# The front of the attention stage is worked beside the last unit of the Mamba layers, in one block of instructions

## Chip, core and metric

One core of a Trainium2 chip runs the whole program in one launch. The metric is the device time in microseconds (us), the median of several executions. All data are float32.

## What is computed

The input `x` is (4, 512, 256): 4 batches, 512 positions, 256 channels. The context is (4, 64, 192). Two parts follow each other.

```python
# part 1: 4 Mamba layers on 64 + 512 positions
p = silu(ctx @ pre_w1) @ pre_w2
h = concat([p, x], axis=1)
for l in range(4):
    h = h + mamba_block(rmsnorm(h, norm_w[l]), ...)
x = rmsnorm(h, final_norm_w)[:, 64:, :]
# inside mamba_block, for 512 channels x 16 states:
#   dA = exp(dt * A);  dBu = dt * B * xi;  s = dA * s + dBu;  y = sum_n C_n * s_n
#   y = (y + xi * D) * silu(z);  return y @ out_proj.T

# part 2: cross attention of 16 heads of 16 channels, and an MLP
xn = layernorm(x, ln1);  yn = layernorm(ctx, ln2)
q = xn @ Wq;  k, v = split(yn @ Wkv)
x = x + softmax(q k^T / 4) v @ Wproj + bproj
x = x + gelu(layernorm(x, ln3) @ W1 + b1) @ W2 + b2
```

## The kernel before

Channels lie on the 128 partitions, positions along the free dimension. The program has two blocks of instructions, one after the other, with all engines meeting in between.

**The layers.** Work goes by 16 units (4 layers by 4 batches); `LAST`, the last one, is unit 15. A unit has 32 steps `s`: a step is one state `n` of one group `g` of two channel tiles. In each step:
- ScalarE computes `dA` (`decay`, L655, two activations). It runs `LEAD` = 3 steps ahead, and `dA` and `st` have 4 slots each.
- VectorE multiplies `u` (in PSUM) by the row B (L813), then scans (L823) into `st`. It waits for the `dA` of the step, and for `y_mm` and `tail_sum` of four steps earlier, which say that the slot is free.
- GpSimd multiplies `st` by the row C (L375, two instructions), then adds the last 64 positions of the step before to `y_tail` (L341).
- TensorE adds the first 512 positions of the step before into PSUM by a matmul with the identity (`state_sum`, L467).

Twice in a unit, `u` is copied into PSUM: at s = 15 and s = 31, 1024 columns by ScalarE (`copy_u`, L665) and 128 by VectorE (L794). The multiply of the next step waits for both. At s = 17 and at s = 1 of the next unit VectorE gates the sum with `silu(z)` (`gate`, L800).

Beside these steps each unit makes the front of the next (norm, projections, convolution, softplus) in a fixed plan by step: `PLAN` for TensorE and the ScalarE copies, `after_step` for ScalarE, and conditions on `s` in the GpSimd loop (TensorTensor instructions of 128x1152: `tail_times_w` L351, `plus_relu` L357, `scaled_input` L364, `norm`, `residual` L327). The output projection of unit i - 1 (chunks `op` 0 to 3, L457, eight matmul records each) lies at s = 2, 3, 16, 17 of unit i. The last unit has no next one, so its steps hold only `op` of unit 14, the rest of its own softplus at s = 2, 4 and 7, and `residual` at s = 19. After its last step come its gate, the four `op` chunks of unit 15 and the residual add.

**The attention.** The second block allocates its own buffers, loads context, weights and constants, and makes a front: layer norm of the context, keys and values (`keys`, `values`, the block forms `kblk` and `vblk`), then the final norm, the first layer norm and the queries of batch 0 (`ms`, `mean1`, `var1`, `query`). Then a loop over 4 batches: in batch b four tiles of scores and softmax (`scores`, `softmax_shift`, `exps`, `normalise`, `turn`), heads and projection, while the front of batch b + 1 and the MLP of batch b - 1 are put in between, in an order written out by hand for each engine. In batch 0 there is no MLP in between.

Order on TensorE at the head of the loop, for batch 0: `scores(0)`, `ms(1)`, `scores(1)`, `scores(2)`, `mean1(1)`, `turn(0)`, `scores(3)`, `turn(1)`, ...

Of the kernel before, what the change touches and what calls it, by code (L numbers as in the profile page):

```python
# [4 lines left out]

F32 = mybir.dt.float32
# [4 lines left out]
P = 128  # L11
# [42 lines left out]
def mamba_xattn_kernel(nc, xT, ctxT, pre_w1, pre_w2, norm_w, in_w, conv_w, conv_b, x_w, dt_w, dt_b,  # L54
                       a_log, d_skip, out_w, fin_w, ln1, ln2, ln3, wq, wkv, wproj, bproj, w1, b1, w2, b2,
                       outT):
    with ExitStack() as top:
        def sb(name, shape, dt=F32, ctx=top):
            return ctx.enter_context(nc.sbuf_tensor(name, shape, dt))

        def sem(name):
            return top.enter_context(nc.semaphore(name))

        h = sb("h", [P, KD, B, T])
        ones = sb("ones", [P, P])
        ident = sb("ident", [P, P])
        mamba_layers(nc, top, h, ones, ident, xT, ctxT, pre_w1, pre_w2, norm_w, in_w, conv_w, conv_b,
                     x_w, dt_w, dt_b, a_log, d_skip, out_w)
        attention_block(nc, top, h, ones, ident, ctxT, fin_w, ln1, ln2, ln3, wq, wkv, wproj, bproj,
                        w1, b1, w2, b2, outT)  # L70


def mamba_layers(nc, top, h, ones, ident, xT, ctxT, pre_w1, pre_w2, norm_w, in_w, conv_w, conv_b,
# [5 lines left out]
    with ExitStack() as ctx:  # L79
        def sb(name, shape, dt=F32):  # L80
            return ctx.enter_context(nc.sbuf_tensor(name, shape, dt))

        def sem(name):
            return top.enter_context(nc.semaphore(name))

        w_in = sb("w_in", [P, KD, 2 * DI])
        w_out = sb("w_out", [P, ET, D])
        w_x = sb("w_x", [P, ET, NX])
        w_dt = sb("w_dt", [NX, DI])
        conv_diag = sb("conv_diag", [P, ET * TAPS, P])  # L90
# [24 lines left out]
        xraw = wexp
        sq = xn[:]
        opo = ser[:, 0:KD, :]
        cst = sb("cst", [P, 4])
        eps, ln_c, sq_c, ex_c = (cst[:, j:j + 1] for j in range(4))
        dA = [sb(f"dA{p}", [P, GT, T]) for p in range(SLOTS)]  # L120
        st = [sb(f"st{p}", [P, GT, T]) for p in range(SLOTS)]
        Bs = sb("Bs", [P, ROWS, T])
        Cs = sb("Cs", [P, ROWS, T])
        rows = nc.dram_tensor("bc_rows", (2, 2 * NS, T), F32, kind="Internal").ap()

        ps = ctx.enter_context(nc.psum_tensor("ps", [P, 8 * BANK], F32))
        y_ps = ps[:, 0:GT * MAIN]
        pj_ps = ps[:, 2 * BANK:2 * BANK + HALF]
        dbu = ps[:, 3 * BANK:3 * BANK + GW]
        u_ps = ps[:, 8 * BANK - GW:8 * BANK]  # L130
        by_tile = lambda ap: ap.rearrange("p (e t) -> p e t", e=GT)

        flat0 = st[0][:].rearrange("p e t -> p (e t)")
        flat1 = st[1][:].rearrange("p e t -> p (e t)")
        pw1 = flat0[0:PC, 0:KC * D].rearrange("p (k d) -> p k d", k=KC)
        pw2 = flat0[:, 512:512 + KD * D].rearrange("p (k d) -> p k d", k=KD)
        cT = flat1[0:PC, 0:KC * B * PRE].rearrange("p (k t) -> p k t", k=KC)
        p1 = flat1[:, 512:512 + KD * B * PRE].rearrange("p (k t) -> p k t", k=KD)
# [12 lines left out]
        pre_mm = sem("pre_mm")
        pre_act = sem("pre_act")
        h_pre = sem("h_pre")
        a_exp = sem("a_exp")
        conv_step = sem("conv_step")
        conv_first_ok = sem("conv_first_ok")
        nega_cur = sem("nega_cur")
        par_cur = sem("par_cur")
        cd_ok = sem("cd_ok")
        sd_ok = sem("sd_ok")  # L160
        squares = sem("squares")
        ss_mm = sem("ss_mm")
        ln_ms = sem("ln_ms")
        rstd_ok = sem("rstd_ok")
        xn_ok = sem("xn_ok")
        xi_mm = sem("xi_mm")
        xraw_ok = sem("xraw_ok")
        cv_mm = sem("cv_mm")
        cv_out = sem("cv_out")
        xc_ok = sem("xc_ok")  # L170
        z_mm = sem("z_mm")
        z_out = sem("z_out")
        sz_ok = sem("sz_ok")
        xp_mm = sem("xp_mm")
        xdbl_ok = sem("xdbl_ok")
        rows_out = sem("rows_out")
        dt_mm = sem("dt_mm")
        dtx_ok = sem("dtx_ok")
        sp_step = [sem(f"sp_step{g}") for g in range(2)]
        sp_act = sem("sp_act")  # L180
        sp_mul = sem("sp_mul")
        sp_ok = sem("sp_ok")
        u_ok = sem("u_ok")
        u_cp = sem("u_cp")
        u_tail = sem("u_tail")
        tail_ok = sem("tail_ok")
        tail_sum = sem("tail_sum")
        tail_gated = sem("tail_gated")
        b_in = [sem(f"b_in{j}") for j in range(PAIRS_AHEAD)]
        c_in = [sem(f"c_in{j}") for j in range(PAIRS_AHEAD)]  # L190
        dA_ok = sem("dA_ok")
        dbu_ok = sem("dbu_ok")
        scanned = sem("scanned")
        c_mul = sem("c_mul")
        y_mm = sem("y_mm")
        skip_mm = sem("skip_mm")
        gated = sem("gated")
        op_mm = sem("op_mm")
        op_out = sem("op_out")
        res_ok = sem("res_ok")  # L200

        PLAN = {0: (("ss", 0), ("ss", 1)), 2: (("op", 0),), 3: (("op", 1),),
                4: (("xi", 0), ("xi", 1)), 5: (("xi", 2), ("xi", 3)),
                **{6 + c: (("cv", c),) for c in range(ET)},
                10: (("xi", 4), ("xi", 5)), 11: (("xi", 6), ("xi", 7)),
                **{8 + c: (("cv", c),) for c in range(ET, 2 * ET)},
                16: (("op", 2),), 17: (("op", 3),), 18: (("xp", 0), ("xp", 1)),
                **{20 + c: (("dt", 2 * c), ("dt", 2 * c + 1)) for c in range(ET)},
                **{23 + c: (("z", c),) for c in range(1, 2 * ET)}, 19: (("z", 0),)}
        FIRST = [(kind, c) for kind, n in (("ss", 2), ("xi", 2 * ET), ("cv", ET), ("z", 2 * ET), ("xp", 2),  # L210
                                           ("dt", 2 * ET)) for c in range(n)]

        KINDS = {"ss": (ss_mm, ln_ms, 2), "xi": (xi_mm, xraw_ok, 2 * ET), "cv": (cv_mm, cv_out, 2 * ET),
                 "z": (z_mm, z_out, 2 * ET), "xp": (xp_mm, xdbl_ok, 2), "dt": (dt_mm, dtx_ok, 2 * ET),
                 "op": (op_mm, op_out, 2 * KD)}

        hs = lambda half: slice(HALF * half, HALF * half + HALF)
        grp = lambda g: slice(GT * g, GT * g + GT)
        early = lambda i, n: isinstance(i, int) and i < n

        def chunks(i, s, ahead):
            return [m for m in PLAN.get(s, ()) if (not early(i, 1) if m[0] == "op" else ahead)]

# [7 lines left out]
        def of_unit(i, m):  # L231
            return i - 1 if m[0] == "op" else i + 1
# [1329 lines left out]
```

## Time and profile before

| | |
|---|---|
| median of 3 runs | 2578.85 us (2578.63 to 2578.89) |
| profiled execution, its own time | 2578.72 us |
| its span | 2577.0 us |
| mean granted TensorE clock | 0.945 of full speed |
| last scan of the layers starts | 2247.23 us |
| first instruction of the attention block | 2268.97 us |
| first scores of batch 0 start | 2306.30 us |

The span is the time from the first to the last instruction of the profiled execution; the time of the execution lies 1.72 us above it. A row of a timeline gives start, duration, engine, line, operation and tiles; in brackets stands the idle time of the engine ahead of it and what ended it. Matmuls of float32 show as two records for each matmul in the code.

### The profile page before, as it was taken

How to read it: one execution, taken by the hardware profiler on the slowest of the kernel's cores; microseconds unless marked ns; L12 is line 12 of the kernel's file. 1: busy time of each engine (PE TensorE's matmuls, PEld its weight loads, DVE VectorE, ACT ScalarE, POOL GpSimd, SP SyncE). 2: the span in 40 equal slices, each digit the busy share in tenths (PEclk: the TensorE clock that was granted, in tenths of full speed). 3: DMA queues.
4: the chain of work that ended last, by engine and by line, in shares of the span. 5: the costliest groups of instructions: out<-in, count | busy, mean ns of one | idle time of the engine just before them, and what ended most of it. 6: DMA issues, size and time to landing. Idle time of an engine off the chain costs nothing. (4 is left out here: it accounts for less than half of the span.)

```text
span 2577.0 us, 21854 instructions
## 1 busy us (share of the span) xinstructions
PE 2195.4 (85%) x6128; PEld 1097.9 (43%) x6128; DVE 2207.2 (86%) x1285; ACT 1622.6 (63%) x2644; POOL 1960.3 (76%) x1705
## 2 busy tenths in 40 slices
PE   7688889898989898989888888989898977667888
PEld 4344444444535353535344444444353533233433
DVE  1899999999999999999999999999999999825552
ACT  5777675858585767676767667675858573223432
POOL 0689898989898998989898989898989898700000
PEclk9799999998999898989999999999999998878999
DMA  3333433443343434433434334434334344110000
GB/s 98 145 146 136 149 130 121 173 148 132 144 147 141 144 139 153 152 130 138 157 138 144 133 120 175 149 129 156 129 139 147 138 148 142 69 51 0 9 9 17
DMA packets 89018, 319.69 MB, mean 124 GB/s; under 512 B 14720, under 2 KB 19264, under 8 KB 88896
## 3 DMA queue, kind: packets, MB, share of 16 engines
q1 hardware_dynamic: 86256, 318.23, 34.4%
q8 instruction: 49, 0.80, 0.1%
q14 instruction: 73, 0.60, 0.1%
q10 hardware_dynamic: 2640, 0.06, 0.1%
HBM read 314.97 MB, written 3.28 MB: 123 GB/s over the span
## 5 line engine op out<-in xcount | busy, mean ns | idle before, releaser
L375 POOL TENSOR_TENSOR st<-st,Cs 128x576 f32<-128x576 f32 x1024 | 1419.4, 1409 | 249.3 <-DVE st L823 249.0
L823 DVE TENSOR_TENSOR_SCAN st<-dA,ps 128x1152 f32<-128x1152 f32 x512 | 1307.1, 2553 | 49.6 <-POOL y_tail L341 3.5
L467 PE MATMUL ps<-st,ident 128*128 128x512 f32 x2048 | 1109.1, 645 | 186.3 <-POOL st L375 104.8
L655 ACT ACTIVATE dA<-dt,nega 128x575 f32<-128x575 f32 x1024 | 765.0, 766 | 94.7 <-DVE st L823 93.2
L813 DVE TENSOR_TENSOR ps<-ps,Bs 128x1152 f32<-128x1152 f32 x512 | 699.4, 1366 | 53.2 <-ACT ps L665 2.2
L467 PEld LDWEIGHTS ps<-st,ident 128*128 128x128 f32 x2048 | 370.7, 198 | 617.1 <-POOL st L375 364.6
L457 PE MATMUL ps<-xn,w_in 128*128 128x288 f32 x1024 | 308.7, 428 | 20.6 <-ACT sz L558 13.4
L457 PEld LDWEIGHTS ps<-xn,w_in 128*128 128x128 f32 x1024 | 198.6, 198 | 186.7 <-ACT wexp L558 51.9
L425 PE MATMUL ps<-wexp,conv_diag 128*128 128x288 f32 x992 | 259.8, 405 | 0.0
L341 POOL TENSOR_TENSOR y_tail<-y_tail,st 128x128 f32<-128x128 f32 x512 | 234.6, 458 | 0.1
L425 PEld LDWEIGHTS ps<-wexp,conv_diag 128*128 128x128 f32 x992 | 188.1, 190 | 97.0 <-issue 43.1
L558 ACT ACTIVATE xc<-ps,par 128x288 f32<-128x288 f32 x124 | 61.8, 499 | 195.0 <-PE ps L425 195.0
L457 PE MATMUL ps<-sz,w_out 128*128 128x288 f32 x512 | 135.0, 407 | 2.9 <-ACT ser L558 1.5
L457 PE MATMUL ps<-rstd,w_dt 16*128 16x288 f32 x256 | 98.6, 469 | 40.1 <-ACT wexp L558 39.3
L558 ACT ACTIVATE wexp<-ps 128x288 f32<-128x288 f32 x128 | 52.5, 410 | 117.4 <-PE ps L457 117.4
L457 PEld LDWEIGHTS ps<-sz,w_out 128*128 128x128 f32 x512 | 96.9, 190 | 53.9 <-issue 30.9
L457 PE MATMUL ps<-xn,ones 128*128 128x288 f32 x128 | 50.1, 528 | 61.1 <-ACT xn L573 60.5
L457 PEld LDWEIGHTS ps<-rstd,w_dt 16*128 16x128 f32 x256 | 39.2, 189 | 138.1 <-ACT wexp L558 125.1
L558 ACT ACTIVATE rstd<-ps 48x288 f32<-48x288 f32 x32 | 12.8, 403 | 122.1 <-PE ps L457 122.1
L351 POOL TENSOR_TENSOR ser<-wexp,ser 128x1152 f32<-128x1152 f32 x31 | 81.7, 2637 | 7.4 <-ACT ser L639 7.4
L357 POOL TENSOR_TENSOR dt<-dt,ser 128x1152 f32<-128x1152 f32 x31 | 81.7, 2637 | 0.0
L364 POOL TENSOR_TENSOR u<-dt,xc 128x1152 f32<-128x1152 f32 x31 | 81.6, 2632 | 0.0
(132 smaller groups left out, 1764.5 us busy)
## 6 DMA issues: line engine op xcount, KB each, us to landing
Bs<-bc_rows SPq DMA_DIRECT2D x256, 576.0 KB, 4.3
Cs<-bc_rows SPq DMA_DIRECT2D x256, 576.0 KB, 3.6
w_in<-in_w_dram SPq DMA_DIRECT2D x4, 1024.0 KB, 5.0
w_out<-out_w_dram SPq DMA_DIRECT2D x4, 512.0 KB, 4.2
w_s<-w_dram SPq DMA_DIRECT2D x2, 1024.0 KB, 8.6
outT_dram<-res SPq DMA_DIRECT2D x8, 256.0 KB, 2.0
h<-xT_dram SPq DMA_DIRECT2D x2, 768.0 KB, 9.8
bc_rows<-rstd SPq DMA_DIRECT2D x16, 72.0 KB, 1.6
```

Source lines behind the costliest of these rows:

```text
L341: nc.gpsimd.tensor_tensor(y, y, st[s % SLOTS][:, :, MAIN:T], ALU.add).then_inc(tail_sum, 1)
L351: nc.gpsimd.tensor_tensor(ser[:, grp(g), :], wexp[:, grp(g), :], ser[:, grp(g), :], ALU.mult).then_inc(sp_mul, 1)
L357: nc.gpsimd.tensor_tensor(d, d, ser[:, grp(g), :], ALU.add).then_inc(sp_ok, 1)
L364: nc.gpsimd.tensor_tensor(u[:, grp(g), :], dt[p][:, grp(g), :], xc[p][:, grp(g), :], ALU.mult).then_inc(u_ok, 1)
L375: nc.gpsimd.tensor_tensor(t[:, e, :], t[:, e, :], Cs[:, s % ROWS, :], ALU.mult).then_inc(c_mul, 1)
L425: mm = nc.tensor.matmul(o[:, cut:HALF], conv_diag[:, et * TAPS + TAPS - 1 - j, :], xraw[:, et, lo + cut - j:lo + HALF - j], start=j == 0, ...
L457: mm = nc.tensor.matmul(o, lhsT, rhs, start=n == 0, stop=n == len(pairs) - 1)
L467: mm = nc.tensor.matmul(y_ps[:, lo:lo + MAIN], ident[:], st[s % SLOTS][:, e, 0:MAIN], start=n == 0, stop=n == NS - 1)
L558: nc.scalar.activation(dst, src, func, bias=bias).then_inc(KINDS[kind][1], 1)
L655: a = nc.scalar.activation(dA[s % SLOTS][:, e, 1:T], dt[p][:, et, 1:T], ACT.Exp, scale=nega[:, et * NS + n:et * NS + n + 1])
L813: nc.vector.tensor_tensor(by_tile(dbu), by_tile(u_ps), row, ALU.mult).then_inc(dbu_ok, 1)
L823: nc.vector.tensor_tensor_scan(st[s % SLOTS][:].rearrange("p e t -> p (e t)"), dA[s % SLOTS][:].rearrange("p e t -> p (e t)"), dbu, 0.0, A ...
```

## The change

- Both parts are in one block. Each engine's program of the layers calls a function `beside(s)` of the attention in each step of the last unit, and the rest follows behind the last unit.
- The attention has no buffers of its own. Its front lies in buffers of the layers that the last unit does not use (`w_in`, `conv_diag`, `xc0`, `dt0`, `xn`, `wexp`, `sz0`, the second half of `ser`), everything that is written behind the last unit in `arena`, one tensor into which the steps' buffers are now cut. The PSUM banks are parts of the layers' `ps`: the front uses bank 2 alone (`pf`).
- What VectorE did in the front, GpSimd does now, and since these instructions read SBUF only, ScalarE copies each mean and the keys there first (`ctx_mean_out`, `keys_out`, `mean1_copy`). The multiply by weight and by 1/rms of VectorE becomes two ScalarE copies with scale (`weighted`) and one GpSimd multiply.
- `op` of unit 14 goes to s = 2 to 5 of the last unit. The four `op` chunks of unit 15 (`last_output`) go behind `scores(0, 0)` and behind `scores(0, 1)`, two each, in banks 0 and 1.
- Context, parameters and `wq`, `wkv`, `wproj` are loaded ahead of the fetch of rows for s = 8 and 9 of the last unit (11 transfers); `w1` and `w2` behind its last gate.

The statements that were in the two blocks and stay as they were are left out below, and changes of indentation too.

```diff
+        block = top.enter_context(nc.Block())
...
+    LAST = {2 + c: (("op", c),) for c in range(2 * KD)}
     def chunks(i, s, ahead):
-            return [m for m in PLAN.get(s, ()) if (not early(i, 1) if m[0] == "op" else ahead)]
+        if not ahead:
+            return list(LAST.get(s, ()))
+        return [m for m in PLAN.get(s, ()) if not (m[0] == "op" and early(i, 1))]
...
 # SyncE, in layer(l, starts, ends), ahead of fetch(i, p, m)
+                    if ends and b == B - 1 and m == 4:
+                        beside()
...
 # SyncE, attention
+        def beside():
+            sp.wait_ge(lay.z_mm, 2 * ET * UNITS)
+            sp.wait_ge(lay.skip_mm, 2 * LAST)
+            sp.wait_ge(lay.tail_ok, LAST)
+            sp.wait_ge(lay.u_ok, 2 * LAST)
...
+        def rest():
+            sp.wait_ge(lay.gated, 2 * UNITS)
+            sp.wait_ge(lay.tail_gated, 2 * UNITS)
+            for t, src in ((w1_s, w1), (w2_s, w2)):
+                sp.dma_start(t, src.rearrange("(k p) e -> p k e", p=P)).then_inc(mlp_w_in, 16)
...
 # GpSimd: mask() holds the memsets of ones_c, eps, vblk and kmask and the four selects
+        def ctx_centre():
+            pool.wait_ge(c_mean_out, 1)
+            nc.gpsimd.tensor_tensor(cT, cT, cq[:, 0, :].unsqueeze(1).broadcast_to([PC, KC, CT]), ...
+        def ctx_scale():
+            pool.wait_ge(c_rs, 3)
+            nc.gpsimd.tensor_tensor(cT, cT, cq, ALU.mult).then_inc(c_scaled, 1)
+        def key_blocks(g):
+            pool.wait_ge(kT_ok, 1)
+            nc.gpsimd.tensor_tensor(kblk[:, g], keys, kmask..., ALU.mult).then_inc(kblk_ok, 1)
+        def scale1_first():
+            pool.wait_ge(rw1_ok, 1)
+            nc.gpsimd.tensor_tensor(x1[0], x1[0], h[:, :, 0, PRE:T], ALU.mult).then_inc(x1_ok, 1)
+        def centre1_first():
+            pool.wait_ge(mean1_out, 1)
+            nc.gpsimd.tensor_tensor(xmf, x1[0], rsf.unsqueeze(1)..., ALU.subtract).then_inc(xm1_ok, 1)
+        def scale2_first():
+            pool.wait_ge(rw2_ok, 1)
+            nc.gpsimd.tensor_tensor(xn, xn, xmf, ALU.mult).then_inc(xs1_ok, 1)
+        # s: 4 mask, 8 ctx_centre, 12 ctx_scale, 15 key_blocks(0), 17 key_blocks(1),
+        #    20 scale1_first, 23 centre1_first, 26 scale2_first
...
 # TensorE; each at the end of its step
+        # s: 7 ctx_mean, 10 ctx_var, 14 keys, 15 values, 18 ms(0), 21 mean1(0), 25 var1(0),
+        #    28 query(0, 0), 29 query(0, 1)
         def rest():
             for b in range(B):
                 scores(b, 0)
+                if not behind:
+                    last_output(0)
+                    last_output(1)
                 if ahead:
                     ms(b + 1)
...
                 scores(b, 1)
+                if not behind:
+                    last_output(2)
+                    last_output(3)
...
 # ScalarE; each at the end of its step
+        def keys_out():
+            act.wait_ge(k_mm, G)
+            nc.scalar.activation(kT, pf.rearrange("p (g t) -> p g t", g=G), ACT.Copy).then_inc(kT_ok, 1)
+        # s: 7 ctx_mean_out, 8 square1(0), 9 ctx_square, 10 ctx_rstd, 13 ctx_shift, 14 keys_out,
+        #    15 values_out, 18 rstd1_first, 21 mean1_copy, 24 square2(0), 25 rstd2_first,
+        #    27 shift1_first, 28 query_out(0, 0), 29 query_out(0, 1) and square1(1)
```

The lists in comments stand for the chains of `if s == ...: ...` in the three `beside(s)`.

## Rows read from the trace of the kernel before

**Rows 1.** The page, busy time, share of the span and instructions of each engine.

```profile
PE 2195.4 (85%) x6128; PEld 1097.9 (43%) x6128; DVE 2207.2 (86%) x1285; ACT 1622.6 (63%) x2644; POOL 1960.3 (76%) x1705
```

**Rows 2.** The page, costliest groups: busy us, mean ns | idle before, releaser.

```profile
L823 DVE TENSOR_TENSOR_SCAN st<-dA,ps 128x1152 f32<-128x1152 f32 x512 | 1307.1, 2553 | 49.6 <-POOL y_tail L341 3.5
```

**Rows 3.** Timeline of all engines in the last unit, steps 12 to 16.

```profile
2167.96 2.55 DVE L823 TENSOR_TENSOR_SCAN st<-dA,ps 128x1152 f32<-128x1152 f32 x1
...
2174.77 2.77 POOL L375 TENSOR_TENSOR st<-st,Cs 128x576 f32<-128x576 f32 x2 [0.93 <-DVE st L823]
...
2177.50 0.45 POOL L341 TENSOR_TENSOR y_tail<-y_tail,st 128x128 f32<-128x128 f32 x1
...
2178.78 0.78 ACT L655 ACTIVATE dA<-dt,nega 128x575 f32<-128x575 f32 x1 [2.67 <-DVE st L823]
2178.85 1.37 DVE L813 TENSOR_TENSOR ps<-ps,Bs 128x1152 f32<-128x1152 f32 x1
...
2180.31 1.03 ACT L665 ACTIVATE ps<-u 128x1024 f32<-128x1024 f32 x1 [0.75 <-DVE ps L813]
...
2180.52 2.55 DVE L823 TENSOR_TENSOR_SCAN st<-dA,ps 128x1152 f32<-128x1152 f32 x1
...
2183.16 1.37 DVE L813 TENSOR_TENSOR ps<-ps,Bs 128x1152 f32<-128x1152 f32 x1
```

**Rows 4.** Timelines of DVE and POOL in the last unit, steps 4 to 10.

```profile
2139.16 2.55 DVE L823 TENSOR_TENSOR_SCAN st<-dA,ps 128x1152 f32<-128x1152 f32 x1
...
2141.52 2.64 POOL L357 TENSOR_TENSOR dt<-dt,ser 128x1152 f32<-128x1152 f32 x1
2144.10 2.78 POOL L375 TENSOR_TENSOR st<-st,Cs 128x576 f32<-128x576 f32 x2
...
2156.09 2.77 POOL L375 TENSOR_TENSOR st<-st,Cs 128x576 f32<-128x576 f32 x2
...
2162.43 2.77 POOL L375 TENSOR_TENSOR st<-st,Cs 128x576 f32<-128x576 f32 x2
```

**Rows 5.** Timeline of all engines, end of the layers and front of the attention.

```profile
2251.38 2.49 PE L467 MATMUL ps<-st,ident 128*128 128x512 f32 x4 [0.33 <-POOL st L375]
...
2253.91 1.22 DVE L800 TENSOR_TENSOR sz<-ps,sz 128x1024 f32<-128x1024 f32 x1 [4.12 <-PE ps L467]
...
2255.23 2.18 PE L457 MATMUL ps<-sz,w_out 128*128 128x288 f32 x8 [1.36 <-DVE sz L800]
...
2271.57 0.41 POOL L1012 TENSOR_SCALAR_AFFINE_SELECT kmask<-kmask 64x256 f32<-64x256 f32 x1
...
2273.31 0.43 SPq L994 DMA_DIRECT2D wq_s<-wq_dram  x1
...
2283.09 0.91 ACT L1312 ACTIVATE cT_l<-cT_l,ln_s 96x256 f32<-96x256 f32 x2 [1.53 <-DVE cT_l L1459]
...
2285.88 1.91 PE L1039 MATMUL mj<-cT_l,wkv_s 96*128 96x256 f32 x8
...
2287.72 3.33 PE L1049 MATMUL po<-wkv_s,cT_l 96*64 96x128 f32 x32
```

**Rows 6.** Timeline of PE at the head of batch 0.

```profile
2306.30 2.08 PE L1086 MATMUL sc<-kblk,qT 64*128 64x256 f32 x8 [0.78 <-ACT qT L1260]
2308.31 2.71 PE L1019 MATMUL pf<-sqf,ones 128*128 128x512 f32 x4
...
2316.30 1.79 PE L1086 MATMUL sc<-kblk,qT 64*128 64x256 f32 x8 [4.21 <-DVE ex L1404]
```

**Rows 7.** Stretches: from:to, length, busy us by engine, granted clock, DMA share, GB/s.

```profile
2292.00:2308.00 16.00, 10.22 (x19) 3.75 (x17) 1.42 (x2) 5.08 (x8) 0.00 (x0) 0.63 0.00 0
2308.00:2324.00 16.00, 10.41 (x40) 5.41 (x40) 11.99 (x12) 4.34 (x5) 0.00 (x0) 0.84 0.00 1
...
2404.00:2420.00 16.00, 14.31 (x39) 5.48 (x38) 2.25 (x3) 5.39 (x6) 0.00 (x0) 1.00 0.04 16
```

**Rows 8.** The page, DMA issues: KB each, median us from issue to landing.

```profile
w_s<-w_dram SPq DMA_DIRECT2D x2, 1024.0 KB, 8.6
```

More of the change, by code:

```diff
@@ L508, in _ @@
-            pe.wait_ge(zeroed, 9)
-            pe.wait_ge(consts, 2)
-            for n, m in enumerate(FIRST):
-                chunk(-1, 1, m, (-1, FIRST[n - 4]) if n >= 4 else None)
-            over_units(unit)
-            end = (UNITS - 1) % 2
-            for e in range(GT):
-                state_sum(UNITS - 1, end, STEPS - 1, e)
-            for c in range(2 * KD):
-                chunk(UNITS, 1 - end, ("op", c), (UNITS, ("op", c - 1)) if c else (UNITS - 1, ("op", 2 * KD - 1)))
+            beside, rest = attention.tensor(pe)
@@ L595, in skip_tails, with _ @@
-            def skip_tails(k, p):
-                if not early(k, 2):
-                    act.wait_ge(tail_gated, 2 * (k - 1))
-                for et in range(ET):
-                    a = nc.scalar.activation(y_tail[p][:, et, :], xc[p][:, et, MAIN:T], ACT.Copy, scale=dsk(et))
-                a.then_inc(tail_ok, 1)
-            def skip_diagonals(k):
+            beside, rest = attention.scalar(act)
+            layers.scalar(act, beside)
+            rest()
+        @block.vector
+        def _(dve):
+            layers.vector(dve)
+            attention.vector(dve)
@@ new lines, in unit @@
+        def unit(i, p, ahead):
+            q = 1 - p
+            for s in range(STEPS):
+                todo = chunks(i, s, ahead)
+                nxt = (i, p, s + LEAD) if s + LEAD < STEPS else (i + 1, q, s + LEAD - STEPS)
+                go = s + LEAD < STEPS or ahead
+                if s == 0 and ahead:
+                    square(i + 1)
+                    copy_params(i + 1)
+                if s + LEAD == STEPS and ahead:
+                    current_nega(i + 1)
+                if go:
+                    decay(*nxt, 0)
+                if s == NS - 1:
+                    copy_u(i, 1)
+                elif s == STEPS - 1 and ahead:
+                    copy_u(i + 1, 0)
+                for m in todo[:1]:
+                    take_chunk(i, p, m)
+                if go:
+                    decay(*nxt, 1)
+                for m in todo[1:]:
+                    take_chunk(i, p, m)
+                if ahead:
+                    after_step(i + 1, q, s)
+                else:
+                    beside(s)
@@ new lines, in scalar @@
+        act.wait_ge(h_pre, KD)
+        act.wait_ge(zeroed, 9)
+        square(0)
+        act.wait_ge(consts, 2)
+        copy_params(0)
+        conv_diagonals(0, range(ET))
+        for m in FIRST:
+            if m == ("xi", 0):
+                finish_rstd(0)
+            elif m == ("xp", 0):
+                silu_xc(0, 0)
+                silu_z(0, 0)
+            elif m == ("dt", ET):
+                for part in range(4):
+                    softplus(0, 0, part)
+            if m[0] != "z":
+                take_chunk(-1, 1, m)
@@ new lines, in beside @@
+        def beside(s):
+            if s == 4:
+                mask()
+            elif s == 8:
+                ctx_centre()
+            elif s == 12:
+                ctx_scale()
+            elif s == 15:
+                key_blocks(0)
+            elif s == 17:
+                key_blocks(1)
+            elif s == 20:
+                scale1_first()
+            elif s == 23:
+                centre1_first()
+            elif s == 26:
+                scale2_first()
+        return beside
@@ new lines, in beside @@
+        def beside(s):
+            if s == 7:
+                ctx_mean_out()
+            elif s == 8:
+                square1(0)
+            elif s == 9:
+                ctx_square()
+            elif s == 10:
+                act.wait_ge(w_in, 128)
+                ctx_rstd()
+            elif s == 13:
+                ctx_shift()
+            elif s == 14:
+                keys_out()
+            elif s == 15:
+                values_out()
+            elif s == 18:
+                rstd1_first()
+            elif s == 21:
+                mean1_copy()
+            elif s == 24:
+                square2(0)
+            elif s == 25:
+                rstd2_first()
+            elif s == 27:
+                shift1_first()
+            elif s == 28:
+                act.wait_ge(lay.sp_ok, 2 * UNITS)
+                query_out(0, 0)
+            elif s == 29:
+                query_out(0, 1)
+                square1(1)
@@ L1328, in _, with rest @@
+        def rest():
             for b in range(B):
                 behind, ahead = b > 0, b + 1 < B
+                if not behind:
+                    last_output_out(0)
+                    last_output_out(1)
                 if ahead:
```

2372 lines of the change are left out of this document (1213 added, 1159 removed).

## Prediction

> **What bounds the kernel now.** I read the page's busy times first. VectorE (86%) leads TensorE (85%) and GpSimd (76%) [rows 1], but these are means over two stages with different limits. The groups then show that VectorE is idle ahead of its 512 scans for 50 us in all [rows 2], and the timeline of a few steps shows why: the multiply of 1.37 us and the scan of 2.55 us follow each other with nothing between, and scan 12 starts at 2167.96, scan 15 at 2180.52, which is 4.11 us a step with 0.2 us for the copy at s = 15 [rows 3]. So the layers are bound by VectorE's steps. In each step GpSimd waits 0.93 us for the scan and ScalarE 2.67 us [rows 3]. Those are the holes into which the change puts work.
>
> Next I read the timeline across the boundary. The last state sum ends at 2253.87, the gate follows, then the four `op` chunks with their copies, one after the other (the first 2.18 us long) [rows 5]; the second block begins at 2268.97, and the first scores start at 2306.30 [rows 6]. From 2253.87 to 2306.30 are 52.4 us in which no scan and no scores run. That stretch is a chain of short instructions, each waiting for one of another engine, with the clock at 0.63 of full speed in its last 16 us [rows 7].
>
> **What leaves the path.** All of the front, the meeting of the engines and the four chunks come off the stretch between last state sum and first scores. In the new order `scores(0, 0)` stands right behind the last state sum on TensorE. It needs the queries, `kblk` and the last multiply, all earlier if the front gets done in time. Removed: 52.4 us. Neither the steady units nor batches 1 to 3 change in their work.
>
> **What the last unit pays.** I follow the four engines through the last unit, in order, by the durations of before.
>
> GpSimd. Without waiting it needs (2162.43 - 2156.09) / 2 = 3.17 us a step [rows 4] against 4.11, so it makes up 0.94 us a step. The new work: `mask` took 3.0 us from 2268.97 to 2271.98 [rows 5], with two small memsets more 3.3. The 128x1024 TensorTensors cost 2.3 each by size, from 2.64 for 128x1152 [rows 4]: five of them. The two over 512 columns of the context cost 1.2 each. Together 17.2 us in 32 steps, for which there are 30 us of holes less what stays there. Multiply 5 started at 2144.10, right behind `plus_relu` [rows 4]; behind the mask it starts at 2147.4, which is 5.7 us behind the end of scan 5 at 2141.71. Multiply 8 starts at 2159.4 instead of 2156.09, multiply 9, behind `ctx_centre`, at 2163.8. How late may it be? Scan s waits for the tail sum of s - 4, and this lies behind multiply s - 3: tail sum 8 is done at 2163.8 + 3.2 = 2167.0, and scan 12 started at 2167.96 [rows 3]. It holds, with 0.9 us to spare. Then 3 steps of 3.17 and `ctx_scale`: multiply 13 starts, and the scaled context is there, at 2177.7.
>
> ScalarE and TensorE at s = 13 to 15. ScalarE waits in `ctx_shift` until 2177.7 and shifts for 0.9 [rows 5]: 2178.6. TensorE can make the keys only behind state sum 13, that is after multiply 13 (2.77) and about 1.1 of matmuls: 2181.5. The keys take 1.9 [rows 5]: 2183.4. `keys_out` is half of the 1024 columns that took 1.03 [rows 3], so about 0.65 with its wait: 2184.1. Only now comes s = 15 on ScalarE: one half of `decay` (0.75) and `copy_u` (1.03) [rows 3], done at 2185.9. VectorE's multiply 16 waits for that copy; it started at 2183.16 [rows 3]. **This is a new stall of 2.7 us.** Bounds: none, if GpSimd is not late (then `copy_u` ends at 2182.8), and 5 us if GpSimd's pieces cost half as much again. I take 2.7, as all durations are those of the same operations.
>
> The rest of the unit. Behind the stall GpSimd has caught up. I find it late by at most 3.1 us from there on (the largest after `residual` and `scale1_first`, at multiply 21), and on time from multiply 29. ScalarE's longest wait is in `mean1_copy` and `square2`, 5 to 6 us, while it is 3 steps, 12.3 us, ahead. The values (3.3 us of matmuls [rows 5]) lie behind the second `copy_u` of the unit and hurt nobody. The second query is copied out at about 2250.6, 6 us ahead of need, even if the queries run at 3.8 us each. So the cost is zero here, and the cover is that lead; without it each further microsecond of ScalarE is one of the scan. Of VectorE's instructions none is added in this unit.
>
> The Trainium skill, "SBUF — State Buffer", says that VectorE and GpSimd share a port pair, and that a VectorE operation with two SBUF inputs and a GpSimd one that reads SBUF shut each other out. In the last unit VectorE's multiply, scan and gate take one operand from PSUM each, so by this rule the added GpSimd work costs it nothing, and the step of before with 2.64 us more on GpSimd [rows 4] agrees. In batch 0 both operands of `normalise` are in SBUF, while GpSimd adds the last residual; no row here shows such a pair, and by that rule up to one residual add could be lost.
>
> SyncE. The last unit's fetch for s = 8 is delayed by 11 issues of about 0.43 us [rows 5], 5 us. Its rows are needed some 25 us later. Cost zero. `w1` and `w2` are now loaded behind the last gate and land 8.6 us after issue [rows 8]; the first MLP matmul belongs to batch 1, a whole batch later. Cost zero.
>
> **What batch 0 pays.** Say the scores start at X. They take 2.08 us [rows 6]; the gate (1.22 [rows 5]) fits under them. The two chunks behind them, 2.2 each [rows 5], stand ahead of `ms(1)`, and VectorE's second softmax waits behind `scale1(1)`, which hangs on `ms(1)`. So 4.4 us are added in full. The other two chunks stand behind `scores(0, 1)`, where TensorE waited 4.21 us for VectorE [rows 6]. They take 4.4, so 0.2 to 0.3 more. The copies add nothing on this path. Sum 4.7. The last residual add (2.64 by [rows 4]) runs beside `normalise`; no row shows such a pair. At worst VectorE waits for 2 us of it, and the wait of the third softmax for `turn(0)` covers part of that. I take zero; bounds 4.4 and 7.
>
> **The sum.** 52.4 - 2.7 - 4.7 = 45.0 us. Span 2577.0 - 45.0 = 2532.0; the execution's own time lies 1.72 above, so 2533.7. That profiled time, 2578.72, is 0.13 below the median of the runs, so the prediction for the median is 2533.8, say 2533.5.
>
> The clock can move this either way. In batch 0 it was 0.84 of full speed in the first 16 us and 1.00 in batch 1 [rows 7], and the same eight matmuls of scores took 2.08 and 1.79 us [rows 6]. The chunks put 8.8 us of matmuls into a stretch that had holes, so batch 0 may run warmer, by up to 4 us on its path; or the switches fall less well, for 2 us. I take no change. The Trainium skill, "TensorE: Matmul & The Clock Gate" (Part 1), says that the throttled state is the default and that activity releases it; by that the denser batch 0 leans to the faster end, near 2530.
>
> **The rivals.**
>
> A. *ScalarE's copy is not late.* If the mask is cheap or GpSimd keeps up, `copy_u` ends in time: 47.7 us saved, 2531. For it: every number of the chain is a duration of before, with no margin for overlap. Against: the chain misses by 2.7 us, and three engines would have to be quicker.
>
> B. *GpSimd falls behind its slots.* The margin at scan 12 is 0.9 us. If the memsets and selects beside a full GpSimd queue, or its operands with a broadcast dimension, cost half as much again (1.6 us at the mask, 0.6 at `ctx_centre`, then 1.2 at each key block), scan 8 and scan 12 each wait 1 to 2 us, and `copy_u` is later by as much again: 4 to 8 us more, 2538 to 2542. For it: no trace shows these forms on GpSimd beside the scans. Against: its whole cost per step is stable to 0.02 us over the unit.
>
> C. *The front's own chain does not finish.* If its hand-offs slip, the queries come after X and batch 0 waits. Each slip of one step costs 4.1 us once the 6 us in hand are used: three slipped steps give about 2540. Little speaks for it.
>
> D. *Slower than before.* ScalarE's lead breaks. Each of its 11 waits for TensorE or GpSimd is behind a state sum, and that behind a scan. As long as ScalarE is ahead, these waits overlap the next scans. Once a wait is longer than the lead of 12.3 us less 1.4 for a decay, the loop closes: scan 2.55, multiply 2.77, state sum 1.1, front matmul 2, copy 0.6, decay 1.44 make 10.5 us a step with an exchange instead of 4.1. Over 11 exchanges that is 70 us, 25 more than the 45 saved: 2604. It decides from 8 such closed steps on. Against: the longest wait that I find is 8 us, at s = 7 and s = 13, with two quiet steps behind most of them.
>
> **How the numbers follow.** My case 0.58 (2530 to 2537 with the clock's share), A 0.15, B 0.14, C 0.06, D 0.03; 0.04 for a cost in the steady units from the new places of the buffers, which would be 0 to 50 us and which nothing in the rows speaks for. The range to hold 8 in 10 takes my case, A and B's lower half: 2528 to 2540. A measurement of this kernel tells a change of 0.2%, 5 us, from none. Faster by over 0.2% holds in all but D and most of the last case: 0.95. Within 0.2%: 0.01. Slower: 0.04.
>
> **What would show it.** In the changed kernel's profile: no gap between the last state sum and the first scores; scores starting near 2256.6; a VectorE gap of 2 to 3 us ahead of multiply 16 of the last unit, ended by ScalarE's copy, and no other over 0.5 us in that unit; GpSimd's multiply 5 about 5.7 us and multiply 9 about 5.6 us behind their scans; batch 0, from its first scores to those of batch 1, 4 to 5 us longer than before. It is wrong if the scans of the last unit have other gaps, if one of units 0 to 14 changes by over 0.2 us, or if batch 0 grows by over 7 us.

## The result, and the profile after

| | before | after |
|---|---|---|
| median | 2578.74 us (4 runs) | 2531.88 us (4 runs, 2527.91 to 2532.93) |
| ratio, 95% interval | | 0.982 (0.9803 to 0.9837) |
| span of the profiled execution | 2577.0 us | 2531.2 us |

The change takes off 46.9 us; 2533.5 was predicted, in a range of 2528 to 2540. Much of what differs from the forecast cancels. All executions of one kernel lie within 0.4% of each other, except the first profiled one of kernel 2 below (3839.56 us at a granted clock of 0.676), which is compared with nothing. I cut the two spans at the same four points and compare the pieces.

| piece | before | after | difference |
|---|---|---|---|
| start to first multiply of the last unit | 2116.22 | 2115.60 | -0.62 |
| from there to the start of the last scan | 131.01 | 134.76 | +3.75 |
| last scan to first scores of batch 0 | 59.07 | 6.56 | -52.51 |
| batch 0, first scores to those of batch 1 | 50.38 | 53.72 | +3.34 |
| rest | 220.32 | 220.56 | +0.24 |

The page after, against [rows 1] and [rows 2]: VectorE is still idle only 50 us ahead of its scans, and GpSimd is busier by 13 us in a shorter span. In this profile the tiles that were cut from one tensor all show as `arena`.

```profile
PE 2194.0 (87%) x6128; PEld 1104.4 (44%) x6128; DVE 2201.2 (87%) x1273; ACT 1622.7 (64%) x2652; POOL 1973.7 (78%) x1714
...
L861 DVE TENSOR_TENSOR_SCAN arena<-arena,ps 128x1152 f32<-128x1152 f32 x512 | 1307.4, 2554 | 49.5 <-POOL arena L380 3.7
...
arena<-w_dram SPq DMA_DIRECT2D x2, 1024.0 KB, 6.3
```

The last line answers to [rows 8]: the MLP weights, issued at 2258.28, still land in good time; the first MLP matmul starts at 2319.66.

The timeline of GpSimd and VectorE in the last unit, steps 5 to 9, against [rows 4]. GpSimd's multiply s needs scan s; how late it is, is counted from the end of that scan to its start. Multiply 5 starts 5.8 us behind scan 5 (2138.54 + 2.55), multiply 9 5.6 us behind scan 9 (2155.00 + 2.55), and scans 8 to 13 still follow without a gap.

```profile
2138.54 2.55 DVE L861 TENSOR_TENSOR_SCAN arena<-arena,ps 128x1152 f32<-128x1152 f32 x1
...
2146.85 2.76 POOL L414 TENSOR_TENSOR arena<-arena 128x576 f32<-128x576 f32 x2
...
2155.00 2.55 DVE L861 TENSOR_TENSOR_SCAN arena<-arena,ps 128x1152 f32<-128x1152 f32 x1
...
2161.95 1.26 POOL L1070 TENSOR_TENSOR xc<-xc 96x512 f32<-96x512 f32 x1
2163.17 2.76 POOL L414 TENSOR_TENSOR arena<-arena 128x576 f32<-128x576 f32 x2
```

The same stretch as [rows 3], steps 13 to 16, all engines. Read from bottom to top: VectorE's multiply 16 waited 3.83 us for ScalarE's copy L704, this stood behind the copy of the keys L1475, this waited 4.64 us for the keys L1142, and these stood behind state sum 13 (L507), which ran at half clock (four records in 3.44 us).

```profile
2176.96 2.76 POOL L414 TENSOR_TENSOR arena<-arena 128x576 f32<-128x576 f32 x2
2177.02 0.91 ACT L1470 ACTIVATE xc<-xc 96x256 f32<-96x256 f32 x2 [1.62 <-POOL xc L1075]
...
2178.41 3.44 PE L507 MATMUL ps<-arena,ident 128*128 128x512 f32 x4 [1.87 <-POOL arena L414]
...
2181.64 2.22 PE L1142 MATMUL ps<-xc,w_in 96*128 96x256 f32 x8
...
2183.90 0.60 ACT L1475 ACTIVATE xc<-ps 128x512 f32<-128x512 f32 x1 [4.64 <-PE ps L1142]
2184.39 0.77 ACT L694 ACTIVATE arena<-arena,nega 128x575 f32<-128x575 f32 x1
2185.06 1.02 ACT L704 ACTIVATE ps<-arena 128x1024 f32<-128x1024 f32 x1
...
2186.28 1.37 DVE L851 TENSOR_TENSOR ps<-ps,arena 128x1152 f32<-128x1152 f32 x1 [3.83 <-ACT ps L704]
```

The end of the unit and the head of batch 0, which were 52 us apart in [rows 5] and [rows 6]. The scores (L1195) start in the instant in which the last state sum ends, and take 1.13 us instead of 2.08. Two output chunks (L1275) follow the gate, then `ms(1)` (L1121). The second pair fits into the wait for the softmax: the third scores start 12.54 us behind the first instead of 10.00, the same 2.5 us later as the end of `ms(1)` (7.25 instead of 4.72). Then GpSimd's residual add (L366) starts, and VectorE's `normalise` multiply (L1648), 1.23 us elsewhere, takes 2.70.

```profile
2255.87 1.12 PE L507 MATMUL ps<-arena,ident 128*128 128x512 f32 x2 [0.23 <-POOL arena L414]
...
2256.92 1.13 PE L1195 MATMUL ps<-conv_diag,ser 64*128 64x256 f32 x8
2257.03 1.23 DVE L838 TENSOR_TENSOR sz<-ps,sz 128x1024 f32<-128x1024 f32 x1 [4.11 <-PE ps L507]
...
2258.31 4.15 PE L1275 MATMUL ps<-sz,w_out 128*128 128x288 f32 x16 [0.25 <-DVE sz L838]
...
2262.29 1.88 PE L1121 MATMUL ps<-dt,ones 128*128 128x512 f32 x4
...
2265.17 4.15 PE L1275 MATMUL ps<-sz,w_out 128*128 128x288 f32 x16
...
2269.46 1.13 PE L1195 MATMUL ps<-conv_diag,ser 64*128 64x256 f32 x8
...
2269.84 2.62 POOL L366 TENSOR_TENSOR h<-h,ser 128x1152 f32<-128x1152 f32 x1 [12.49 <-ACT ser L1518]
...
2270.85 2.70 DVE L1648 TENSOR_TENSOR arena<-arena 128x1024 f32<-128x1024 f32 x1
...
2273.60 1.09 PE L1207 MATMUL ps<-ident,arena 128*128 128x128 f32 x8 [1.10 <-DVE arena L1648]
```

### The profile page after: what moved, and what is told of

It reads as the page before. It is cut to its first block and busy times, and to the rows that moved or that the text cites. A ratio compares the mean times of both kernels' runs of the same rounds, so it can differ in the third digit from the quotient of the medians.

```text
span 2531.2 us, 21861 instructions
## 1 busy us (share of the span) xinstructions
PE 2194.0 (87%) x6128; PEld 1104.4 (44%) x6128; DVE 2201.2 (87%) x1273; ACT 1622.7 (64%) x2652; POOL 1973.7 (78%) x1714
## 5 line engine op out<-in xcount | busy, mean ns | idle before, releaser
L414 POOL TENSOR_TENSOR arena<-arena 128x576 f32<-128x576 f32 x1024 | 1419.1, 1408 | 232.2 <-DVE arena L861 232.0
L861 DVE TENSOR_TENSOR_SCAN arena<-arena,ps 128x1152 f32<-128x1152 f32 x512 | 1307.4, 2554 | 49.5 <-POOL arena L380 3.7
L507 PE MATMUL ps<-arena,ident 128*128 128x512 f32 x2048 | 1109.7, 647 | 170.7 <-POOL arena L414 87.7
L851 DVE TENSOR_TENSOR ps<-ps,arena 128x1152 f32<-128x1152 f32 x512 | 699.5, 1366 | 56.9 <-ACT ps L704 6.0
L507 PEld LDWEIGHTS ps<-arena,ident 128*128 128x128 f32 x2048 | 374.0, 199 | 588.2 <-POOL arena L414 329.3
L694 ACT ACTIVATE arena<-dt,nega 128x575 f32<-128x575 f32 x512 | 382.2, 765 | 17.6 <-DVE arena L861 16.9
L694 ACT ACTIVATE arena<-arena,nega 128x575 f32<-128x575 f32 x512 | 379.8, 764 | 17.5 <-DVE arena L861 16.9
L380 POOL TENSOR_TENSOR arena<-arena 128x128 f32<-128x128 f32 x512 | 234.0, 457 | 0.1
L597 ACT ACTIVATE wexp<-ps 128x288 f32<-128x288 f32 x128 | 52.5, 410 | 117.8 <-PE ps L497 117.8
L597 ACT ACTIVATE arena<-ps,par 128x288 f32<-128x288 f32 x64 | 31.9, 499 | 102.0 <-PE ps L465 102.0
L597 ACT ACTIVATE xc<-ps,par 128x288 f32<-128x288 f32 x60 | 29.9, 499 | 95.4 <-PE ps L465 95.4
```

The lines of the kernel that those rows point to most:

```text
L380: nc.gpsimd.tensor_tensor(y, y, st[s % SLOTS][:, :, MAIN:T], ALU.add).then_inc(tail_sum, 1)
L414: nc.gpsimd.tensor_tensor(t[:, e, :], t[:, e, :], Cs[:, s % ROWS, :], ALU.mult).then_inc(c_mul, 1)
L507: mm = nc.tensor.matmul(y_ps[:, lo:lo + MAIN], ident[:], st[s % SLOTS][:, e, 0:MAIN], start=n == 0, stop=n == NS - 1)
L597: nc.scalar.activation(dst, src, func, bias=bias).then_inc(KINDS[kind][1], 1)
L694: a = nc.scalar.activation(dA[s % SLOTS][:, e, 1:T], dt[p][:, et, 1:T], ACT.Exp, scale=nega[:, et * NS + n:et * NS + n + 1])
L851: nc.vector.tensor_tensor(by_tile(dbu), by_tile(u_ps), row, ALU.mult).then_inc(dbu_ok, 1)
```

## Experiments

All kernels start from the changed one. The kernel before was run again beside each of three groups of them (medians 2577.95, 2574.75 and 2576.12 us), and whole times are compared as ratios to those; what an edit did is read from the pieces of the profiled spans:

| kernel | ratio (95%) | start to last unit | unit to last scan | last scan to batch 1 | rest |
|---|---|---|---|---|---|
| before | 1 | 2116.22 | 131.01 | 109.45 | 220.32 |
| changed | 0.982 (0.9803 to 0.9837) | 2115.60 | 134.76 | 60.28 | 220.56 |
| 1 keys after copy | 0.981 (0.9797 to 0.9824) | 2116.08 | 131.03 | 61.00 | 220.69 |
| 2 light mask | 0.9801 (0.9784 to 0.9819) | 2110.44 | 131.22 | 60.66 | 220.48 |
| 3 heavy mask | 0.9829 (0.9816 to 0.9842) | 2115.34 | 135.35 | 60.09 | 220.52 |
| 4 front behind | 1.0023 (1.0012 to 1.0033) | 2115.27 | 131.03 | 115.07 | 220.63 |
| 5 ms first | 0.979 (0.9777 to 0.9804) | 2115.69 | 134.86 | 51.33 | 219.32 |
| 6 residual later | 0.9812 (0.9798 to 0.9825) | 2111.16 | 135.06 | 57.73 | 220.25 |
| 7 all outputs first | 0.9842 (0.9828 to 0.9856) | 2109.69 | 135.07 | 64.53 | 220.31 |
| 8 = 1 + 5 | 0.9789 (0.9776 to 0.9802) | 2110.54 | 131.04 | 55.41 | 219.21 |
| 9 = 1 + 5 + residual behind | 0.9782 (0.9764 to 0.98) | 2114.88 | 130.98 | 51.84 | 218.90 |

The first column moves by 6.5 us among kernels that do the same there; this is spread, treated at the end.

**1. Keys after the copy of u** (TensorE, ScalarE, GpSimd)

```diff
-            elif s == 14:
-                keys()
-            elif s == 15:
-                values()
+            elif s == 16:
+                keys()
+            elif s == 17:
+                values()
 # keys_out and values_out likewise; key_blocks at s = 17 and 18
```

> Keys and values two steps later (s = 16 and 17), so that the second copy of u no longer stands behind the keys on ScalarE. Theory (the stall ahead of multiply 16 is this queueing): the VectorE gap of 3.8 us before multiply 16 goes to under 0.3, no other gap over 0.5 us comes in its place, scores start 3.5 us earlier, time about 2528.3. Rival (the front as a whole is as long as the unit, so the wait reappears later in the unit or ahead of the scores): gap gone, but scores start less than 1 us earlier, time about 2532.

Measured: 2528.0 us; the wait ahead of multiply 16 is gone and the unit takes 131.03 us, 3.73 less. The copy now ends at 2181.33, 1.7 us ahead of multiply 16, and the keys' wait of 5.0 us still exists, but hides in ScalarE's lead:

```profile
2180.32 1.01 ACT L704 ACTIVATE ps<-arena 128x1024 f32<-128x1024 f32 x1
...
2182.97 1.44 ACT L694 ACTIVATE arena<-arena,nega 128x575 f32<-128x575 f32 x2 [0.94 <-DVE arena L861]
2183.03 1.37 DVE L851 TENSOR_TENSOR ps<-ps,arena 128x1152 f32<-128x1152 f32 x1
...
2189.43 0.60 ACT L1475 ACTIVATE xc<-ps 128x512 f32<-128x512 f32 x1 [5.01 <-PE ps L1142]
```

The queueing is the cause; the rival (the front is as long as the unit) falls.

**2. Light mask**, and the same kernel once more

```diff
+        def selects():          # the kmask memset and its four selects, out of mask()
...
-            elif s == 15:
-                key_blocks(0)
+            elif s == 15:
+                selects()
 # key_blocks at s = 17 and 18
```

> The kmask memset and the four selects (2.2 us of GpSimd) go from s = 4 to s = 15; the keys stay at s = 14. Theory (the copy is late because GpSimd is 3 us late at multiply 13): multiply 13 starts 2.2 us nearer to its scan, and the gap before multiply 16 falls from 3.8 to about 1.6 us; time about 2529.8. Rival (the gap is set by the place of the keys behind state sum 13, however punctual GpSimd is): gap stays 3.5 us or more, time unchanged, 2532.

> The kernel with kmask and its selects at s = 15 once more, since its first profile cannot be compared. Theory (the copy of u is late because GpSimd is late at multiply 13): multiply 13 starts within 1.1 us of its scan and the gap ahead of multiply 16 is 3.8 - 2.2 = 1.6 us, or up to 0.9 us off that by the clock of state sum 13 and the keys. Rival (place of the keys alone): gap 3.5 us or more.

The other executions of the first launch gave a ratio of 0.9805 (0.979 to 0.9821), the second launch 2524.53 us, 0.9801; the table and the rows are of the second. With GpSimd less late, multiply 13 starts 0.7 us behind its scan instead of 3.0, and the wait falls from 3.83 to 0.33 us, more than the 2.2 us of GpSimd taken away. The rest is the clock: state sum 13 took 2.5 us (2170.97 to 2173.46) instead of 3.44 and the keys 1.89 instead of 2.22.

```profile
2169.50 2.78 POOL L414 TENSOR_TENSOR arena<-arena 128x576 f32<-128x576 f32 x2
...
2170.97 1.12 PE L507 MATMUL ps<-arena,ident 128*128 128x512 f32 x2 [1.88 <-POOL arena L414]
2172.34 1.12 PE L507 MATMUL ps<-arena,ident 128*128 128x512 f32 x2 [0.24 <-POOL arena L414]
2173.30 1.89 PE L1146 MATMUL ps<-xc,w_in 96*128 96x256 f32 x8
2175.23 0.60 ACT L1479 ACTIVATE xc<-ps 128x512 f32<-128x512 f32 x1 [3.40 <-PE ps L1146]
...
2177.60 1.37 DVE L851 TENSOR_TENSOR ps<-ps,arena 128x1152 f32<-128x1152 f32 x1 [0.33 <-ACT ps L704]
```

So GpSimd's lateness at multiply 13 makes the stall, and the rival (the place alone) falls.

**3. Heavy mask**

```diff
             nc.gpsimd.memset(vblk, 0.0).then_inc(zeroed, 1)
+            for g in range(G):
+                nc.gpsimd.memset(kblk[:, g], 0.0).then_inc(zeroed, 1)
```

> Two memsets of 128x1024 more (1.9 us) at s = 4. Theory (GpSimd may be 6.5 us late before the slots bind): multiply 5 is 7.0 us behind its scan instead of 5.2, the tail sum of step 4 comes about 1 us after scan 8 could start, so a gap of 1 us ahead of scan 8; the rest of the 1.9 us comes back as a longer wait for the copy of u (4.7 us); together 1.9 us, time about 2533.8. Rival (GpSimd's lateness is absorbed): no gap at scan 8 and the one before multiply 16 unchanged, time 2532.

Measured: 2532.97 us, the unit 0.6 us longer, not 1.9. Half of the expectation held: scan 8 now waits for the tail sum of step 4, at the place and nearly in the amount foreseen. Multiply 5 was 7.5 us late here, against 5.8 in the changed kernel; the expectation had counted from 5.2.

```profile
2148.38 2.76 POOL L414 TENSOR_TENSOR arena<-arena 128x576 f32<-128x576 f32 x2
...
2151.68 2.55 DVE L861 TENSOR_TENSOR_SCAN arena<-arena,ps 128x1152 f32<-128x1152 f32 x1 [1.15 <-POOL arena L380]
...
2179.97 1.12 PE L507 MATMUL ps<-arena,ident 128*128 128x512 f32 x2 [1.87 <-POOL arena L414]
...
2181.34 1.12 PE L507 MATMUL ps<-arena,ident 128*128 128x512 f32 x2 [0.24 <-POOL arena L414]
...
2182.30 1.89 PE L1145 MATMUL ps<-xc,w_in 96*128 96x256 f32 x8
```

The second half failed: the wait for the copy was 3.36 us, not 4.7. Multiply 13 started 1.6 us later (2178.52), but state sum 13 and the keys ran at full clock here and gave 1.2 us back (2.9 us from the end of the multiply to that of the keys instead of 4.1). A stall behind TensorE can't be told closer than this clock allows.

**4. Front behind the unit**

```diff
-                if not ahead:
-                    beside(s)
...
+        for s in range(STEPS):      # behind the last unit, on TensorE, ScalarE and GpSimd
+            beside(s)
```

> One block, early loads and GpSimd's share as in the changed kernel, but the whole front of batch 0 is run behind the last unit instead of beside it. Theory (the gain is the overlap alone): no stall of 3.8 us in the unit, but 46 us of chain between last state sum and first scores (sum of the durations in the changed kernel's profile): scores near 2303, time about 2577, so nearly nothing of the 46 us is left. Rival (joining the blocks and loading early gave a good part, up to 3.4 + 5 us for the block change and the wait for the first loads, and the four output chunks): time about 2565 or below.

Measured: 2583.73 us, slower than before. The unit is free of the stall (131.03), but the chain from the last scan to batch 1 is 115.07 us. The granted clock in the front alone:

```profile
2252.90:2308.60 55.70, 27.37 (x70) 14.61 (x69) 1.23 (x1) 15.96 (x27) 17.51 (x16) 0.69 0.11 38
```

```profile
2269.40 5.59 PE L1153 MATMUL ps<-w_in,xc 96*64 96x128 f32 x32 [0.69 <-ACT xc L1475]
```

The overlap is worth 50.8 us to this front (spans of 2582.0 and 2531.2), and the time that the rival gives (2565 or below, a good part from joining) did not come. That joining is worth nothing is not shown, though, because the front is not the one of before. There it took 37.3 us (2268.97 to 2306.30); here, with nothing to cover it, 55.7 us, and the output chunks no longer stand in that stretch. Its pieces follow each other strictly, its means and keys are copied first, where VectorE's multiply by weight and 1/rms took 1.42 us there are two ScalarE copies (1.33) and a GpSimd multiply (2.34), and the clock of 0.69 makes the matmuls longer: the values took 5.59 us. What joining and early loads save may lie hidden under that; no run keeps VectorE's front in one block. My own 2577 was 7 us short: I had summed the chain to 46 us at the durations of the covered front.

**5. ms(1) first**

```diff
                 scores(b, 0)
-                if not behind:
-                    last_output(0)
-                    last_output(1)
                 if ahead:
                     ms(b + 1)
...
 # last_output(0), (1) behind scores(0, 1); (2) ahead of turn(0, 1); (3) ahead of turn(0, 3)
 # the copies of ScalarE in the same order
```

> ms(1) directly behind the first scores; output chunks 0 and 1 behind the second scores, chunk 2 ahead of turn(1), chunk 3 ahead of turn(3), where TensorE waits. Theory (the first two chunks lengthen batch 0 by their 4.15 us and the wait for the gate because ms(1) stands behind them): batch 0 from its first scores to those of batch 1 falls from 53.7 to about 49.5 us, time about 2527.8. Rival (batch 0 is bound by VectorE's softmax, the chunks are hidden anyway): under 1 us, time 2531.5.

Measured: 2522.01 us; last scan to batch 1 is 9.0 us shorter, twice what was expected, and the rival falls. `ms(1)` starts 1.06 us behind the first scores instead of 5.37, so 4.3 us are put down to the reorder. The rest goes with a granted clock of 0.96 instead of 0.84 in batch 0, and with a first `normalise` that is not held up (1.23 us); no run separates these two. The two windows, changed kernel and this one:

```profile
2256.90:2310.60 53.70, 38.83 (x145) 20.40 (x144) 28.19 (x28) 17.76 (x24) 3.08 (x2) 0.84 0.11 40
```

```profile
2257.10:2301.90 44.80, 35.56 (x147) 18.65 (x146) 26.63 (x28) 17.76 (x24) 4.07 (x2) 0.96 0.14 47
```

**6. Residual later**

```diff
         gate_tail(UNITS - 1, (UNITS - 1) % 2, 1)
+        pool.wait_ge(att_ok, 1)
         residual(UNITS - 1)
```

> GpSimd's last residual add waits for the first normalise. Theory (VectorE's multiply of two SBUF operands took 2.70 instead of 1.23 us because GpSimd's add ran beside it): the multiply takes 1.23, turn(0) starts 1.1 us earlier, and the add now lies beside instructions that read PSUM or one operand, which keep their durations; time about 2531. Rival (the 2.70 is something of the first normalise itself): it stays 2.70.

Measured: 2527.69 us. The first `normalise` takes 1.22 us (the rival falls), and the add, now beside a reduction and a subtraction that read PSUM, leaves these at 1.22 and 1.23.

```profile
2266.70 1.22 DVE L1651 TENSOR_TENSOR arena<-arena 128x1024 f32<-128x1024 f32 x1
2267.84 1.22 DVE L1637 TENSOR_REDUCE arena<-ps 128x16 f32<-128x1024 f32 x1
2268.00 2.62 POOL L366 TENSOR_TENSOR h<-h,ser 128x1152 f32<-128x1152 f32 x1 [14.80 <-DVE arena L1651]
...
2269.34 1.23 DVE L1641 TENSOR_TENSOR arena<-ps,arena 128x1024 f32<-128x1024 f32 x1 [0.28 <-PE ps L1210]
```

Last scan to batch 1 is 2.6 us shorter, of which the multiply explains 1.5 at most; the rest goes with a clock of 0.90 in batch 0.

**7. All outputs first**

```diff
+                if not behind:
+                    for c in range(2 * KD):
+                        last_output(c)
                 scores(b, 0)
```

> All four output chunks ahead of the first scores. Theory: the gate (1.4 us) and four chunks (8.3 us) stand before the scores, the first softmax no longer covers them: against the changed kernel the two chunks that were in TensorE's wait (4.15 us) and the scores under the gate (1.1 us) are added, about 5 us, time about 2537. Rival (the chunks are hidden only by warm clock and order does not matter): within 1 us of 2532.

Measured: 2535.33 us; last scan to batch 1 is 4.25 us longer than in the changed kernel. About 5 were expected, one pair of chunks (4.15) and the scores that the gate no longer covers (1.1). The residual add started at 2261.26 here, ahead of the first `normalise`, which took 1.22 us; that gives back what it had cost in the changed kernel, so the 4.25 are not the chunks alone. The rival (order does not matter) falls.

**8. Keys late and ms(1) first**

> Both edits: keys and values at s = 16 and 17, and ms(1) ahead of the output chunks. Theory: the two gains lie in different stretches and add up, 3.5 + 4.2 us: time about 2524. Rival (the earlier scores find the second batch's square or the gate not ready): under 5 us in all, 2527 or more.

Measured: 2521.89 us, two pieces shorter by 3.7 and 4.9 us. The rival (under 5 us in all) falls, but the second gain is 4.1 us smaller than that of kernel 5, at the same clock (0.96). The trace shows most of it: the residual add runs beside the fourth `normalise`, and started first. The multiply took 2.2 us longer, and the transposes behind it (L1207) 1.97 us instead of 1.09.

```profile
2276.69 2.61 POOL L366 TENSOR_TENSOR h<-h,ser 128x1152 f32<-128x1152 f32 x1 [27.88 <-ACT ser L1519]
...
2276.99 3.40 DVE L1650 TENSOR_TENSOR arena<-arena 128x1024 f32<-128x1024 f32 x1
2280.44 1.97 PE L1207 MATMUL ps<-ident,arena 128*128 128x128 f32 x8 [5.58 <-DVE arena L1650]
```

In kernel 5 the same two had met the other way round: VectorE's multiply started 0.09 us ahead, kept its 1.23 us, and GpSimd's add took 3.62.

```profile
2285.59 1.23 DVE L1650 TENSOR_TENSOR arena<-arena 128x1024 f32<-128x1024 f32 x1
2285.68 3.62 POOL L366 TENSOR_TENSOR h<-h,ser 128x1152 f32<-128x1152 f32 x1 [28.13 <-ACT ser L1519]
```

**9. The same with the residual behind the fourth normalise** (`pool.wait_ge(att_ok, QT)` ahead of `residual`)

> Keys and values at s = 16 and 17, ms(1) ahead of the output chunks, and GpSimd's last residual add behind the fourth normalise of batch 0, where VectorE waits for TensorE. Theory (in the run with both earlier edits VectorE's fourth normalise took 3.40 instead of 1.23 us because the add had started 0.3 us before it, and the transposes behind it then ran at half clock): the multiply takes 1.23, batch 0 falls from 48.5 to 44.8 us, time 3.7 us under that run's. Rival (the longer batch 0 there is the clock alone): multiply 1.23, batch 0 stays above 47.5.

Measured: 2520.86 us, ratio 0.9782 to before. Batch 0 takes 44.76 us as in kernel 5 and as expected, at a clock of 1.00, and both instructions keep their durations (1.22 and 2.63); its rival (the clock alone) falls. In pieces kernels 9 and 8 are 13.9 and 9.9 us under the changed one without the first column. The whole time was to fall by 3.7 us against kernel 8 and fell by 1.0; the two can't be told apart by it (intervals overlap, and the first column of kernel 9 is 4.3 us longer).

## Why the prediction was right

- *Removed, 52.4 us.* Measured 52.5. The scores start with the end of the last state sum.
- *GpSimd's course through the unit.* Multiply 5 was 5.8 us late (5.7 said), multiply 9 5.6 (5.6), multiply 21 3.1 (3.1), and no scan waited. Kernel 3 showed that the margin was real: 1.8 us more at multiply 5, and scan 8 waited 1.15.
- *The new stall, 2.7 us.* **This term was mis-sized**: 3.75. Its place and its chain were as said, and kernels 1 and 2 took it away from either end. The step that was off is "about 1.1 of matmuls" for state sum 13: behind the multiply it ran at half clock and took 2.1 us (2179.7 to 2181.9), which is the 1.0 missing. The keys, taken at 1.9, ended 2.0 us behind it.
- *Batch 0, 4.7 us.* **Mis-sized too**: 3.3. The first pair of chunks is on the path as said, but for 2.5 us and not 4.4: `ms(1)` starts 3.4 us later than before, as the scores ran faster, and was itself 0.8 us shorter (1.88 instead of 2.71); the second pair cost nothing. The residual add, taken at zero, cost VectorE 1.5 us and the path 1.1, the wait of `turn(0)` for it. The rule drawn on from the Trainium skill, "SBUF — State Buffer" (Who interferes with whom), on two SBUF operands told of this; by that rule the trace agrees, in both orders (kernels 5 and 8). Its other half agrees as well: in the last unit scans and multiplies kept 2.55 and 1.37 us beside all of GpSimd's work.
- *Clock.* Over batch 0 it was 0.83 before and 0.84 after, so "no change" held as a mean only. The first 23.0 us ran at 0.96 (0.83 before, up to the same `turn(1)`), the other 30.7 at 0.75 (0.83); of the growth 2.2 us lie in the first part and 1.1 in the second, where TensorE's work is the same. The leaning to a warmer clock came in kernels 5, 8 and 9 (0.96 to 1.00). I estimate it at about 3 us in kernel 5, the 9.0 less 4.3 of the reorder and 1.1 to 1.5 of the `normalise`; why it came there is open.
- The sum, 45.0 us, against 45.8 in the spans: the two errors (-1.05 and +1.4) nearly cancel, and the start was 0.6 us earlier. That the sum fits so closely is luck: neither term was right to better than a quarter.
- *The signs set ahead.* The gap ahead of multiply 16 was 3.83 us, not 2 to 3, and batch 0 grew by 3.3, not 4 to 5. One sign of being wrong did appear: of units 0 to 14 four were shorter and three longer, each by 1.1 to 1.7 us, where 0.2 was allowed. It does not speak for a cost of the buffers' new places: the other kernels, which share those places and do the same in these units, differ from each other by as much (last section). A steady cost within that spread is not excluded.
- *Rivals.* A (copy not late) is what kernel 2 made by hand. B's mechanism exists (kernel 3) but GpSimd's forms with a broadcast operand cost what size says (1.26 and 2.35 us). C did not occur: the second query was out at 2251.8, 5 us ahead. D stays untested: of the lead of 12.3 us, ScalarE's waits in the unit took at most 9.1 (for the first output chunk of unit 14) and 8.6 (for `ms(0)`), and no scan waited for it.

## What to carry to other kernels

Work between two stages that is rewritten so that it can be covered must then be covered: the same kernel with the front moved behind the unit was slower than before. Before putting a hand-off into an engine's queue, ask what stands behind it within the next step; here one copy due at a fixed step paid for the whole exchange, and a shift by two steps freed it. Order independent work behind what others wait for (`ms(1)` ahead of the output chunks), and keep a GpSimd TensorTensor away from VectorE's multiplies of two SBUF operands.

## What was not expected of the hardware

The spread between executions. The stretch up to the last unit's first multiply took 2109.69 to 2116.08 us in the changed kernel and its variants, which don't differ there, and 2116.22 before. The places are the gates at s = 1. VectorE waits at 14 unit boundaries for TensorE's last state sum, mostly either about 0.7 or 2.1 to 2.4 us, and which of them it is changes from one execution to the next: 26.7 us in all in the kernel before, 25.0 in the changed one, 20.3 in kernels 7 and 8. Here are TensorE ahead of the second of these gates and the gate itself, before and changed:

```profile
350.50 2.20 PE L457 MATMUL ps<-xn,ones 128*128 128x288 f32 x4 [3.31 <-ACT xn L573]
352.49 1.76 PE L467 MATMUL ps<-st,ident 128*128 128x512 f32 x2
...
356.12 1.22 DVE L800 TENSOR_TENSOR sz<-ps,sz 128x1024 f32<-128x1024 f32 x1 [2.43 <-PE ps L467]
```

```profile
351.31 1.21 PE L497 MATMUL ps<-xn,ones 128*128 128x288 f32 x4 [3.29 <-ACT xn L612]
352.36 1.02 PE L507 MATMUL ps<-arena,ident 128*128 128x512 f32 x2
...
355.25 1.22 DVE L838 TENSOR_TENSOR sz<-ps,sz 128x1024 f32<-128x1024 f32 x1 [0.73 <-PE ps L507]
```

The same matmuls, behind the same wait of 3.3 us for ScalarE, run at 1.2 GHz in one and at 2.4 GHz in the other; that is 1.7 us of VectorE each time. Over the boundaries this makes up to 6.4 us, 0.25% of the time, as much as most of the edits above are worth; only the pieces of a trace tell those apart. Why the clock has fallen at one boundary and not at another is open.
